# Five of six first-layer chunks in split f32r products instead of four, with new slots for their steps

**Profiler page.** The page is one execution under the profiler, slowest core; times in us unless marked ns, Lnnn a source line. Parts: engine busy times, 40 slices in busy tenths (PEclk is TensorE's granted clock), DMA queues, the critical chain, the costliest instruction groups (busy, mean ns, idle before and its releaser), DMA issues.

```text
span 2194.0 us, 45095 instructions
## 1 busy us (share of the span) xinstructions
PE 2106.7 (96%) x9089; PEld 1687.0 (77%) x9089; DVE 1929.3 (88%) x5264; ACT 1882.2 (86%) x6628; POOL 1224.1 (56%) x1186
## 2 busy tenths in 40 slices
PE   0799999999999999999999999999999999999998
PEld 0587888888788878878887887878888788887875
DVE  1688999999999999999999999999999999998983
ACT  1597998899898989989898998989998899897984
POOL 7746466474656646564664656466574646654220
PEclk9999999999999999999999999999999999999999
DMA  3789899898989989898998989898998989898780
GB/s 101 156 170 198 159 198 194 186 193 173 208 166 205 188 184 197 171 202 172 201 189 187 196 169 203 170 207 180 193 197 170 197 173 210 175 197 173 140 148 1
DMA packets 173705, 389.32 MB, mean 177 GB/s; under 512 B 32437, under 2 KB 57893, under 8 KB 173337
## 3 DMA queue, kind: packets, MB, share of 16 engines
q0 software_dynamic: 94560, 273.84, 68.6%
q1 hardware_dynamic: 78520, 113.00, 16.9%
q10 hardware_dynamic: 434, 0.79, 0.1%
HBM read 99.01 MB, written 7.35 MB: 48 GB/s over the span
## 4 chain that ended last, share of the span: by engine, by line
PE 84%; DMA 7%; ACT 4%; issue 2%; POOL 2%; DVE 1%; SPq 0%; ACTq 0%; POOLq 0%; DVEq 0%
PE parts L1230 23%; PE parts L1232 23%; PE parts L1231 23%; DMA lanes<-scaled 7%; PE x_sum L1194 5%; ACT scaled L791 3%; PE x_sum L1189 3%; PE x_sum L1190 2%; PE x_sum L1191 2%; POOL rows L585 2%; PE x_sum L1177 1%; PE parts L1262 0%; PE turned L1160 0%; DMA one<-spread_from 0%; PE parts L1263 0%
## 5 line engine op out<-in xcount | busy, mean ns | idle before, releaser
L1230 PE MATMUL parts<-w_high,x_high 128*128 128x512 f32 (+1 forms) x2560 | 1046.3, 409 | 11.6 <-ACT scaled L791 5.3
L1085 DVE SCALAR_TENSOR_TENSOR lanes<-parts,act_fields,lanes 128x128 f32<-128x128 f32 x3328 | 947.1, 341 | 116.7 <-PE parts L1232 111.0
L1231 PE MATMUL parts<-w_low,x_high 128*128 128x512 f32 (+1 forms) x2560 | 988.6, 386 | 3.7 <-issue 3.7
L1232 PE MATMUL parts<-w_high,x_low 128*128 128x512 f32 (+1 forms) x2560 | 989.6, 387 | 0.0
L791 ACT ACTIVATE scaled<-parts,act_fields 128x128 f32<-128x128 f32 x3072 | 874.0, 402 | 116.3 <-PE parts L1232 94.1
L791 ACT ACTIVATE lanes<-parts,act_fields 128x128 f32<-128x128 f32 x3072 | 864.1, 421 | 92.3 <-PE parts L1232 71.6
L585 POOL DMA_INDIRECT rows<-tbl,idx x651 | 742.9, 1141 | 198.7 <-issue 191.1
L1230 PEld LDWEIGHTS parts<-w_high,x_high 128*128 128x128 f32 x2560 | 482.0, 188 | 145.8 <-issue 19.4
L1231 PEld LDWEIGHTS parts<-w_low,x_high 128*128 128x128 f32 x2560 | 482.1, 188 | 117.5 <-issue 30.3
L1232 PEld LDWEIGHTS parts<-w_high,x_low 128*128 128x128 f32 x2560 | 481.2, 188 | 100.9 <-issue 3.9
L614 POOL DMA_DIRECT2D lanes<-scaled x256 | 244.3, 954 | 533.4 <-ACT scaled L791 494.5
(11 more groups left out here) (121 smaller groups left out, 844.0 us busy)
## 6 DMA issues: line engine op xcount, KB each, us to landing
lanes<-scaled POOLq DMA_DIRECT2D x256, 768.0 KB, 9.4
lanes<-lanes POOLq DMA_DIRECT2D x256, 256.0 KB, 7.3
other<-spread_from SPq DMA_DIRECT2D x189, 234.0 KB
one<-spread_from SPq DMA_DIRECT2D x128, 234.0 KB
rows<-tbl,idx POOLq DMA_INDIRECT x651, 2.3
rest<-rest_high SPq DMA_DIRECT2D x126, 64.0 KB
other<-spread_from SPq DMA_DIRECT2D x63, 66.0 KB
rest<-rest_low SPq DMA_DIRECT2D x63, 64.0 KB
```

Of the source, the lines that this page charges most:

```text
L1085: nc.vector.scalar_tensor_tensor(out=into, in0=part, scalar=scale, in1=into if made else b2_rows[:], op0=ALU.mult, op1=ALU.add).then_inc(t ...
L1230: nc.tensor.matmul(into, high, w2_high[:, w], start=True, stop=False)
L1231: nc.tensor.matmul(into, high, w2_low[:, w], start=False, stop=False)
L1232: nc.tensor.matmul(into, low, w2_high[:, w], start=False, stop=True).then_inc(parts_made, 1)
```

**Timings so far.**

| what | before |
|---|---|
| time, median of three runs | 2196.06 us (2194.4 to 2197.3) |
| profiled execution: time, span | 2195.82 us, 2194.0 us |
| TensorE busy | 2106.7 us (96%) |
| VectorE busy | 1929.3 us (88%) |
| ScalarE busy | 1882.2 us (86%) |
| GpSimd busy | 1224.1 us (56%) |
| chain that ended last | TensorE 84%, DMA 7%, ScalarE 4%, issue 2%, GpSimd 2%, VectorE 1% |

**Computes.**

```python
e = jnp.stack([tbl_f[ids[:, f]] for f in range(39)], axis=1)       # 2048 x 39 x 16
x1 = relu(einsum('bhd,bmd,shm->bsd', e, e, W1) + b1)                # 128 sums of field pairs
x2 = relu(einsum('bhd,bmd,shm->bsd', x1, e, W2) + b2)               # 128 more, from x1 and the fields
z = concatenate([x1.sum(-1), x2.sum(-1)], -1)
h = concatenate([z, dense_ctx], 1)
h = maximum(h @ W_top1 + b_top1, 0)
h = maximum(h @ W_top2 + b_top2, 0)
y = h @ W_top3
```

**Patch.** Chunk 1 joins the split chunks 2 to 5, so it has a high copy, a low subtraction and three f32r products where it had one f32 product. The slots of all the steps are spread anew, and a slot of the low parts can hold two. Where the head uses the chunks in another order (2, 3, 4, 5, 0, 1), the waits count by that order. To make room in SBUF, the first layer's weights are loaded into `lanes`, which is free until the first tile, and only chunk 0's sum stays in `w1`; the second top layer's weights are loaded in the last tile into `rows` and `fields_t`, once their fields are no longer wanted, instead of in the head. The diff, cut to its core:

```diff
@@ -28,7 +28,8 @@
 ONES, OTHERS = 2, 3
 CHUNKS = ONES * OTHERS
 CHUNK_SHIFTS = 3
-SPLIT = (2, 3, 4, 5)
+SPLIT = (1, 2, 3, 4, 5)
+WHOLE = 1
 NS = len(SPLIT)
 SHIFTED = CHUNK_SHIFTS * FIELDS
 EXTRA = P - SHIFTED
...
@@ -76,11 +77,11 @@
 LATER_AT = (3, 4)
 SOONER_AT = (3, 4)
 USE_ORDER = [0, 1, 2, 3, 4, 5, CHUNKS]
-PAIRS_AT = {(2, 9): (2, 0), (0, 1): (1, 1), (0, 3): (1, 2), (0, 6): (1, 3), (1, 1): (1, 4), (1, 3): (1, 5)}
-USE_AT = {(3, 7): (2, 0), (0, 6): (1, 1), (1, 4): (1, 2), (1, 6): (1, 3), (2, 2): (1, 4),
-          (2, 5): (1, 5), (2, 7): (1, CHUNKS)}
-HIGH_AT = {(0, 7): (1, 2), (1, 0): (1, 3), (1, 5): (1, 4), (1, 7): (1, 5)}
-LOW_AT = {(0, 9): (1, 2), (1, 1): (1, 3), (1, 6): (1, 4), (1, 9): (1, 5)}
+PAIRS_AT = {(2, 9): (2, 0), (0, 1): (1, 1), (0, 3): (1, 2), (1, 1): (1, 3), (1, 3): (1, 4), (1, 6): (1, 5)}
+USE_AT = {(3, 7): (2, 0), (1, 0): (1, 1), (1, 3): (1, 2), (2, 1): (1, 3), (2, 3): (1, 4),
+          (2, 6): (1, 5), (2, 8): (1, CHUNKS)}
+HIGH_AT = {(0, 4): (1, 1), (0, 7): (1, 2), (1, 4): (1, 3), (1, 7): (1, 4), (1, 8): (1, 5)}
+LOW_AT = {(0, 6): [(1, 1)], (0, 9): [(1, 2)], (1, 9): [(1, 3), (1, 4)], (2, 1): [(1, 5)]}
 REST_AT = (2, 3, 3)
 REST_HIGH_AT = (2, 3, 7)
 REST_LOW_AT = (3, 0, 1)
...
@@ -93,8 +94,8 @@
                   (3, 3): (2, 0)}
 FIRST_USE_AT = {(1, 2): (1, 2), (1, 4): (1, 3), (1, 6): (1, 4), (1, 8): (1, 5), (2, 0): (1, 0), (2, 2): (1, 1),
                 (2, 4): (1, CHUNKS)}
-FIRST_HIGH_AT = {(0, 5): (1, 2), (0, 8): (1, 3), (1, 2): (1, 4), (1, 5): (1, 5)}
-FIRST_LOW_AT = {(0, 9): (1, 2), (1, 1): (1, 3), (1, 3): (1, 4), (1, 6): (1, 5)}
+FIRST_HIGH_AT = {(0, 5): (1, 2), (0, 8): (1, 3), (1, 2): (1, 4), (1, 5): (1, 5), (1, 8): (1, 1)}
+FIRST_LOW_AT = {(0, 9): [(1, 2)], (1, 1): [(1, 3)], (1, 3): [(1, 4)], (1, 6): [(1, 5)], (1, 9): [(1, 1)]}
 X1_AT = (2, 8)
 SPLIT_AT = (3, 1)
 FOLD_AT = {(0, 6): [1], (1, 6): [2], (2, 3): [3], (2, 6): [4], (2, 9): [5], (3, 3): [6], (3, 6): [7, 0]}
...
@@ -136,6 +137,10 @@
 
 def head_place(c):
     return HEAD_ORDER.index(c) + 1
+
+
+def split_place(c, nth):
+    return (SPLIT if nth is None else [x for x in HEAD_ORDER if x in SPLIT]).index(c) + 1
 
 
 def one_first(i):
...
@@ -199,7 +204,7 @@
         rest_high = sb("rest_high", [P, QCOLS], f32r)
         rest_low = sb("rest_low", [P, QCOLS], f32r)
         rest = sb("rest", [REST_ROWS, 2, QCOLS], f32r)
-        w1 = sb("w1", [P, CHUNKS, S1])
+        w1 = sb("w1", [P, WHOLE, S1])
         w1_rest = sb("w1_rest", [REST_ROWS, S1], f32r)
         w1_rest_whole = sb("w1_rest_whole", [REST, S1])
         w2_high = sb("w2_high", [P, FIELDS * S2], f32r)
...
@@ -214,7 +219,6 @@
         p1_t = sb("p1_t", [P, BATCH])
         p2 = sb("p2", [P, TILES, S2])
         wt1_sb = sb("wt1_sb", [P, 2, H1])
-        wt2_sb = sb("wt2_sb", [P, H1 // P, H2])
         wt3_sb = sb("wt3_sb", [P, H2 // P])
         b2_rows = sb("b2_rows", [P, S2])
         bt1_sb = sb("bt1_sb", [P, H1 // P])
...
@@ -231,6 +235,7 @@
 
 
         w2_raw = lanes[:].rearrange("p d n -> p (d n)")[:, 0:FIELDS * S2]
+        w1_both = lanes[:].rearrange("p d n -> p (d n)")[:, FIELDS * S2:FIELDS * S2 + CHUNKS * S1].rearrange("p (c s) -> p c s", s=S1)
         after = scaled[:].rearrange("p a n -> p (a n)")
         w1_other = after[:, 0:CHUNKS * S1].rearrange("p (c s) -> p c s", s=S1)
         w1_rest_a_sb = after[0:REST, CHUNKS * S1:(CHUNKS + 1) * S1]
...
@@ -344,11 +350,12 @@
 
         dense_loaded = sem("dense_loaded")
         wt1_dense_loaded = sem("wt1_dense_loaded")
+        wt2_loaded = sem("wt2_loaded")
 
         USES = CHUNKS + 1
         REST_LOADS = 16 * 4
         REST_COPIES = 16 * 3
-        TOP_LOADS = 6
+        TOP_LOADS = 5
 
         rows_out = spread_from.rearrange("f d b -> (f d) b")
 
...
@@ -414,12 +421,11 @@
             sp.dma_start(w2_raw, w2_t).then_inc(w2_loaded, 16)
             sp.dma_start(b2_rows[:], bass.AP(tensor=b2.tensor, offset=b2.offset,
                                              ap=[[0, P], [1, S2]])).then_inc(top_loaded, 16)
-            sp.dma_start(w1[:], w1_a).then_inc(w1_loaded, 16)
+            sp.dma_start(w1_both, w1_a).then_inc(w1_loaded, 16)
             sp.dma_start(w1_other, w1_b).then_inc(w1_loaded, 16)
             sp.dma_start(w1_rest_a_sb, w1_rest_a).then_inc(w1_loaded, 16)
             sp.dma_start(w1_rest_b_sb, w1_rest_b).then_inc(w1_loaded, 16)
             sp.dma_start(wt1_sb[:], wt1[0:2 * P, :].rearrange("(c p) n -> p c n", p=P)).then_inc(top_loaded, 16)
-            sp.dma_start(wt2_sb[:], wt2.rearrange("(c p) n -> p c n", p=P)).then_inc(top_loaded, 16)
             sp.dma_start(wt3_sb[:], wt3).then_inc(top_loaded, 16)
             sp.dma_start(bt1_sb[:], bt1).then_inc(top_loaded, 16)
             sp.dma_start(bt2_sb[:], bt2).then_inc(top_loaded, 16)
...
@@ -551,6 +557,13 @@
 
                     sp.wait_ge(rest_made, TILES)
                     sp.dma_start(wt1_dense, wt1[2 * P:2 * P + DENSE, :]).then_inc(wt1_dense_loaded, 16)
+                    sp.wait_ge(gathered, (TILES - 1) * (16 * FIELDS) + LATE_TABLES * 16)
+                    sp.wait_ge(fields_copied, TILES)
+                    sp.wait_ge(fields_out, TILES * (16 * OUT_DMAS))
+                    for piece in range(2):
+                        sp.dma_start(wt2_parts[piece].rearrange("p (c n) -> p c n", n=H2),
+                                     wt2[2 * P * piece:2 * P * (piece + 1), :].rearrange("(c p) n -> p c n", p=P)
+                                     ).then_inc(wt2_loaded, 16)
                 else:
                     wait_spread_read(t)
                     write_fields(t + 1)
...
@@ -709,8 +722,8 @@
             act.wait_ge(w1_rest_summed, 1)
             nc.scalar.activation(w1_rest[0:REST, :], w1_rest_whole[:], ACT.Copy).then_inc(w1_rest_high_made, 1)
             nc.scalar.activation(w1_rest[2 * REST:REST_ROWS, :], w1_rest_whole[:], ACT.Copy).then_inc(w1_rest_high_made, 1)
-            act.wait_ge(w1_made, 1)
-            nc.scalar.activation(w1_high[:], w1[:, SPLIT[0]:SPLIT[-1] + 1, :], ACT.Copy).then_inc(w1_high_made, 1)
+            act.wait_ge(w1_made, 2)
+            nc.scalar.activation(w1_high[:], w1_both[:, SPLIT[0]:SPLIT[-1] + 1, :], ACT.Copy).then_inc(w1_high_made, 1)
             act.wait_ge(top_loaded, 16 * TOP_LOADS)
             keep_first_fields_t()
             act.wait_ge(first_out, 16 * (BLOCKS_T - 2))
...
@@ -719,8 +732,9 @@
             spread_other(act, 0, 1)
             spread_other(act, 0, 2)
             spread_other(act, 0, 0)
-            for c in SPLIT:
-                make_pairs_high(c, 0, nth=0)
+            for c in HEAD_ORDER:
+                if c in SPLIT:
+                    make_pairs_high(c, 0, nth=0)
             keep_x1(0, 0, nth=0)
             make_rest_high(0, first=True)
 
...
@@ -734,6 +748,8 @@
                     act.wait_ge(wt1_dense_loaded, 16)
                 if (name, piece) == ("dense", 0):
                     act.wait_ge(dense_loaded, 16)
+                if (name, piece) == ("wt2", 0):
+                    act.wait_ge(wt2_loaded, 2 * 16)
                 if name == "last_p1":
                     act.wait_ge(p1_made, TILES)
                 if (name, piece) == ("p1", 0):
...
@@ -903,10 +920,10 @@
                 nc.vector.tensor_tensor(out=pairs[0:k, c, :], in0=one[0:k, q % 2, i, :], in1=other[0:k, q % 2, j, :],
                                         op=ALU.mult).then_inc(pairs_made, 1)
 
-            def make_pairs_low(c, quarter):
+            def make_pairs_low(c, quarter, nth=None):
 
                 s, n = SPLIT.index(c), chunk_size(c)
-                dve.wait_ge(pairs_high_made, quarter * NS + (s + 1))
+                dve.wait_ge(pairs_high_made, quarter * NS + split_place(c, nth))
                 nc.vector.tensor_tensor(out=pairs_low[0:n, s, :], in0=pairs[0:n, c, :],
                                         in1=pairs_high[0:n, s, :].bitcast(f32),
                                         op=ALU.subtract).then_inc(pairs_low_made, 1)
...
@@ -1025,7 +1043,10 @@
             nc.vector.memset(rest_other[:], 1.0).then_inc(ones_made, 1)
 
             dve.wait_ge(w1_loaded, 4 * 16)
-            nc.vector.tensor_tensor(out=w1[:], in0=w1[:], in1=w1_other, op=ALU.add).then_inc(w1_made, 1)
+            nc.vector.tensor_tensor(out=w1[:], in0=w1_both[:, 0:WHOLE, :], in1=w1_other[:, 0:WHOLE, :],
+                                    op=ALU.add).then_inc(w1_made, 1)
+            nc.vector.tensor_tensor(out=w1_both[:, WHOLE:CHUNKS, :], in0=w1_both[:, WHOLE:CHUNKS, :],
+                                    in1=w1_other[:, WHOLE:CHUNKS, :], op=ALU.add).then_inc(w1_made, 1)
             nc.vector.tensor_tensor(out=w1_rest_whole[:], in0=w1_rest_a_sb, in1=w1_rest_b_sb,
                                     op=ALU.add).then_inc(w1_rest_summed, 1)
 
...
@@ -1034,7 +1055,7 @@
                                     op=ALU.subtract).then_inc(w1_rest_low_made, 1)
 
             dve.wait_ge(w1_high_made, 1)
```

(34 more changed lines are left out.)

**Estimate beforehand.** The prediction took TensorE to bound the kernel: 2196 us, less 11.5 saved by the split, plus 4 for stalls and 1.4 for the head, gave 2190 us, range 2180 to 2203.

**Effect.** Change in run time: +3.3%.

The changed kernel takes 2268.34 us (median of four runs, 2268.04 to 2269.52) against 2195.55 us before: a ratio of 1.0329, 95% interval 1.0312 to 1.0345. It is 72.8 us slower, outside the range of the prediction.

The account below looks back on a forecast made before the run.

Parts of the forecast that it names:

- TensorE bounds the kernel where the change acts: Steady thousand microseconds: TensorE was taken as the limit, busy for 994.26, against VectorE's 928.13 and ScalarE's 901.09.
- the split saves 0.18 us a quarter: Each of 64 quarters: three f32r passes, 0.91 us, replace a whole f32 chunk, 1.09 us; 11.5 us saved in all.
- the head gets 1.4 us longer: Head: one added copy and one subtraction in series were to cost 1.4 us.
- the added copy and subtraction would make ScalarE and VectorE lag: Per quarter: 702 ns more on ScalarE, 682 ns on VectorE; ScalarE to lag about 2.1 us over slabs d=0 and d=1.
- the stalls would be 0.05 to 0.1 us a quarter more: Quarters: small extra stalls of TensorE, some 4 us over the run.
- the other four banks hold a lag of 2.7 us: Slabs d=0 and d=1: four of five banks hold 12 products, 2.7 us, just above ScalarE's lag of about 2.1 us.
- the strongest way to a slower kernel: Slabs d=0 and d=1: lag exceeds the banks, TensorE waits 0.3 us a quarter, about 2205 us; slower by over 0.2%: 0.24.
- the late load of the second top layer's weights: Last tile: this load was to end long before its use and cost nothing.

**Why the prediction was wrong.**

The main cause: the new slots put the use of chunk 3 only two groups behind its low part. VectorE makes the low part behind group 9 of slab 1, written (1, 9), and TensorE uses it behind (2, 1). Two groups are six products at 0.2275 us from start to start, 1.4 us, but the low part ends 2.1 us after TensorE's last product of (1, 9). TensorE stands there about 1.0 us in every quarter. With chunk 3's low part moved from (1, 9) to (1, 6) and nothing else, the kernel took 2201.4 us, not 2268.3: one entry carries 66.9 of the 72.8 us. With the new slots and chunk 1 left whole it still took 2255.1 us, 58.7 us more than the 2196.4 us of the kernel before on that chip; with chunk 1 split in the old slots it took 2191.9 us, 4.6 us less than the kernel before. So most of the loss comes with the slots alone. The split gains a little in the old slots and costs 13.3 us in the new ones.

Step by step:

- That TensorE bounds the kernel where the change acts: right for the kernel before. In the changed kernel the bound is a wait between two programs, with TensorE's busy time down from 994.26 to 973.99 us of 1000 and VectorE's and ScalarE's down as well.
- That the split saves 0.18 us a quarter, 11.5 us in all, on the path: right in direction where no handover of a low part comes much too late. With the split in the old slots the kernel gained 4.6 us. The trace of that kernel shows where most of the missing gain may lie: in one quarter of each tile TensorE waited for the low parts of chunks 2 and 3, about 0.55 us a tile or 9 us in all (an estimate from the starts in one tile). No run separates this from the waits for PSUM banks.
- That the head gets 1.4 us longer: not shown. The first product of layer 2 started 1 us later in the changed kernel (78.11 us, not 77.11), but at 76.93 us in the kernel that differs from it only in the slot of chunk 3's low part, with the same head (one execution of each).
- That the added copy and subtraction would make ScalarE and VectorE lag, and that the stalls would be 0.05 to 0.1 us a quarter more, some 4 us, because the other four banks hold a lag of 2.7 us: this is the step that failed. It worked out ScalarE's lag alone and asked only whether the banks can take it, and that was not where time went: with the split in the old slots the waits for banks that ScalarE holds were 6.0 us in the records, where they were 21.1 us before. It did not set each chunk's slot of use against the slot of its low part. TensorE meets the lag a second time at every split chunk, and there the allowance is the number of groups between the two slots. In the kernel before the four distances were five, five, six and six groups; in the changed kernel they are four, four, two, four and five for chunks 1 to 5. Two groups give 1.4 us, and of the 2.1 us measured VectorE's scalings of group (1, 9) and the subtraction alone take 1.46 us.
- That the strongest way to a slower kernel was the banks overflowing in slabs 0 and 1, at 2205 us: the wrong mechanism and too small. The stand came at the low part's semaphore, and it cost about 1.0 us a quarter, not 0.3.
- That the late load of the second top layer's weights costs nothing: the trace agrees, with 65.2 us from the start of the last DMA that adds ScalarE's results, to the end, against 66.6 us before.

Why one late subtraction stops all of TensorE: the changed kernel's trace shows no product of layer 2 starting between 1223.20 and 1224.34 us, where it stands for chunk 3's low part, although their operands did not depend on chunk 3. The Trainium skill, page "PSUM — Partial Sum Buffer", section "Engine vs sequencer instructions", says that TensorE's matmuls start and complete in program order and that the queues of ScalarE and VectorE are strict FIFO. The trace agrees: VectorE, too, made chunk 5's pairs at 1221.49 and a fold ahead of chunk 3's low part, although chunk 3's high part had been ready since 1220.66.

**What to carry to other kernels.**

When steps of one engine are placed by hand between those of another, count for each produced tile the distance between its producer's slot and its consumer's slot, in the consumer's time, and compare it with the lag at which the producer runs and with the time of the producer's own steps in between; do it for every entry that moves, since the shortest is hit first. Here moving one low part from two groups ahead of its use to five gave back 66.9 us; with five groups at chunks 2 and 3 short waits were still left in one quarter of each tile. Buffers that absorb a lag in one stream do nothing for a second handover with a shorter allowance. Where all engines get less busy at once and the time rises, look for such a handover and not for a full engine.

**What the runs showed beside that.**

A wait of TensorE is larger than its idle time in the records: at chunk 3 the profile shows 0.74 us of idle, but the starts lie 1.14 us apart where 0.23 us is usual, and the next 0.33 us, because a product's recorded 0.39 us reaches past the start of the next one. Each such wait is thus under-reported by some 0.27 us ((1.14 - 0.23) + (0.33 - 0.23) - 0.74). And with TensorE's uses moved later by one to two groups the kernel lost its stand at chunk 3 but waited for banks held by ScalarE 71 times, 32.1 us in the records, where it had 8 such waits in the changed kernel: moving a consumer away from a late producer was worth 44.7 us, moving the producer 66.9 us.
